# Attention probabilities turned by a DMA transpose, exponentials kept in PSUM, three rotating pairs of score banks

### What is the reference?

```python
# x: (2, 1024, 512) f32; 32 heads, nope 128, rope 64, v 128; q_lora 192, kv_lora 64
q = rms_norm(x @ wq_a.T) @ wq_b.T            # per head: 128 nope + 64 rope, rope part rotated
kv = x @ wkv_a.T                             # latent 64 + shared rope key 64
k_nope, v = split(rms_norm(kv_c) @ wkv_b.T)
scores = (q_nope . k_nope + q_pe . k_pe) * scale, causal mask
probs = softmax(scores)                      # (2, 32, 1024, 1024)
attn = (probs @ v) @ wo.T
x = x + layernorm(attn(layernorm(x)))
# FFN: base product 512x512 + bias, rank-64 LoRA, 16 experts, top 2 of a router
x = x + layernorm(ffn(layernorm(x)))
```

### What does the change do?

1. The 128x128 transposes of the probabilities leave TensorE. ScalarE writes the exponentials back in place in PSUM, then copies them as the high f16 part (times 16384) to SBUF, and VectorE writes the low f16 part from the same banks; both are up to 1024 columns wide instead of 512. SyncE then issues one DMA transpose per score entry, of the high and low parts together (128 x 2048 f16, the last entry of a head 128 x 1024), into a ring of five buffers.
2. The two transpose banks become a third pair of score banks; entries rotate over three pairs, and a pair is free when the low part of its entry is written. The latent product of an entry is issued five entries later.
3. The turned sums and the late folding use the half of banks 6 and 7 that is idle at that point.
4. SBUF room for the rings comes from the split feed-forward weights: they are stored to HBM during the first batch entry's pairs, and loaded again at the end of each batch entry's pairs.

```diff
-AHEAD = 2
+SLOTS = 3
+LAG = 5
@@ ScalarE, one score entry
-                ins = act.activation(probs[:, e % 2, lo:hi], ps[:, bank:bank + 2, :].rearrange("p b s -> p (b s)")[:, lo:hi],
+                ins = act.activation(scores_of(e)[:, lo:hi], scores_of(e)[:, lo:hi],
                                      ACT.Exp, bias=nmax[:, k:k + 1], accum_out=rsum[:, a, i:i + 1])
-            ins.then_inc(probs_ready, 1)
+            ins.then_inc(exp_done, 1)
+            if not (first and b == 0 and a == 0):
+                act.wait_ge(parts_turned[j], head_no(b, p, a) * 16)
+            act.wait_ge(exp_done, s_no(b, p, e) + 1)
+            act.activation(parts[j][:, 0:cols], scores_of(e)[:, 0:cols], ACT.Copy,
+                           scale=PSCALE).then_inc(hi_ready, 1)
-                for n, _ in groups_of(e):
-                    act.wait_ge(turned, tg_no(b, p, first, n) + 1)
-                    act.activation(pT_h[:, n % PT_RING, :], ps[:, 4 + n % 2, :], ACT.Copy,
-                                   scale=PSCALE).then_inc(pT_hi, 1)
@@ VectorE
-        def low_parts(b, p, first, e):
-
-            for n, _ in groups_of(e):
-                dve.wait_ge(pT_hi, tg_no(b, p, first, n) + 1)
-                dve.scalar_tensor_tensor(out=pT_l[:, n % PT_RING, :], in0=ps[:, 4 + n % 2, :], scalar=PSCALE,
-                                         in1=pT_h[:, n % PT_RING, :], op0=ALU.mult,
-                                         op1=ALU.subtract).then_inc(pT_lo, 1)
+        def low_part(b, p, e):
+
+            if ENTRIES[e][0] == "S":
+                j, cols = ring_of(e), width_of(e)
+                dve.wait_ge(hi_ready, s_no(b, p, e) + 1)
+                dve.scalar_tensor_tensor(out=parts[j][:, cols:2 * cols], in0=scores_of(e)[:, 0:cols], scalar=PSCALE,
+                                         in1=parts[j][:, 0:cols], op0=ALU.mult, op1=ALU.subtract).then_inc(lo_ready, 1)
         def pair(b, p, first, last, fold):
             for e in range(NE):
-                if e + 1 in Q_SLOT and not last:
-                    a = ENTRIES[e + 1][1]
-                    exchange(p * 2 + (2 + a + b * NH), a)
-                ahead(b, p, e, last)
-                low_parts(b, p, first, e)
+                largest(b, p, e)
+                if e == 0 and not first:
+                    exchange(head_no(b, p, 1), 1)
+                if e == 1 and first:
+                    exchange(head_no(b, p, 1), 1)
+                if e - 1 == Q_SLOT[0] and not last:
+                    exchange(head_no(b, p + 1, 0), 0)
+                if e:
+                    low_part(b, p, e - 1)
@@ SyncE
+        def turn_parts(b, p, first, e):
+
+            j, s = ring_of(e), s_no(b, p, e)
+            if not (first and b == 0 and s < RINGS):
+                sp.wait_ge(weighed, s - (RINGS - 1))
+                sp.sem_inc(turn_passed, 1)
+            sp.wait_ge(lo_ready, s + 1)
+            sp.sem_inc(turn_passed, 1)
+            sp.dma_start_transpose(turned[j][:, :, :], parts[j][:, :]).then_inc(parts_turned[j], 16)
@@ TensorE
+            if e >= SLOTS or not first:
+                before = (e - SLOTS) % NE
+                of = p if e >= SLOTS else p - 1
+                if ENTRIES[before][0] == "S":
+                    pe.wait_ge(lo_ready, s_no(b, of, before) + 1)
+                elif not (last and e >= SLOTS):
+                    pe.wait_ge(q_copied, head_no(b, of + 1, ENTRIES[before][1]) + 1)
...
+            j, n = ring_of(e), width_of(e) // P
+            pe.wait_ge(parts_turned[j], (head_no(b, p, a) + 1) * 16)
+            for k, (i, blk) in enumerate(blocks_of(e)):
+                out = ps[:, 6 + a, i * KL:(i + 1) * KL]
+                hi, lo = turned[j][:, k, :], turned[j][:, n + k, :]
...
         def pair(b, p, first, last, fold):
             for e in range(NE):
...
-                for n, cols in groups_of(e):
-                    wait_free(b, p, first, n)
-                    turn(n, lambda k: probs[:, e % 2, cols.start + k * P:cols.start + (k + 1) * P])
...
+                issue(b, p, e, first, last)
+                if e >= LAG:
+                    weigh(b, p, first, e - LAG, fold)
+                elif not first:
+                    weigh(b, p - 1, False, e - LAG + NE, False)
@@ the end of a batch entry's pairs, SyncE
+            sp.dma_start(work[:, 8 * SEQ:].bitcast(F16)[:, 0:WAR + WB],
+                         split_weights[:, 0:WAR + WB]).then_inc(wb_reloaded, 16)
             sp.dma_start(base_b, io["base_b"].broadcast_to([P, HID])).then_inc(bias_loaded, 16)
+            sp.dma_start(we, split_weights[:, WAR + WB:]).then_inc(we_reloaded, 16)
```

More of the change, by code:

```diff
@@ L81, in tiles_of, with width_of @@
     return out
[L84 to L99, removed]
+def width_of(e):
+    return len(blocks_of(e)) * P
+RINGS = len(TILES)
 LOW_HALF, HIGH_HALF = slice(ROPE, ROPE + ROPE // 2), slice(ROPE + ROPE // 2, P)
-PT_RING = 4
-assert FOLD == 2 and NE % 2 == 0 and len(TG) % PT_RING == 0
+assert FOLD == 2 and NE % SLOTS == 0 and NE == 2 * (RINGS + 1)
 class InOrder:
@@ L224, in build, with pair_of_parts @@
     late = fold_staging(*(of_pairs(half, PAIRS - 2, SEQ) for half in range(2)))
+    def pair_of_parts(half, first, n, cols):
+        return of_pairs(half, first, n * BANK).bitcast(F16)[:, 0:n * 2 * cols]
     RAW = PAIRS - 2 - GC
+    war_parts = pair_of_parts(0, 3, 1, KC * AR)
+    wb_parts = [pair_of_parts(half, 4, 2, HID) for half in range(2)]
+    we_parts = pair_of_parts(1, RAW, GC, HID)
     we_raw, wb_raw = of_pairs(0, RAW, GC * HID), of_pairs(1, PAIRS - 3 - KC, KC * HID)
     war_raw = of_pairs(1, PAIRS - 3, KC * AR)
+    war, wb, we = carve(work[:, 8 * SEQ:].bitcast(F16), WAR, WB, WE)
+    war_h, war_l = (tiles(x, KC) for x in carve(war, KC * AR, KC * AR))
+    wb_h, wb_l = (wb.rearrange("p (k n c) -> p k n c", n=2, c=HID)[:, :, n, :] for n in range(2))
+    we_h, we_l = (we.rearrange("p (k n c) -> p k n c", n=2, c=HID)[:, :, n, :] for n in range(2))
     px, pxn, pxT_h, pg, _ = carve(work, SEQ // P * HID, PG * HID, PG * HID // 2, PG * GC * P, SEQ // 2)
@@ L265, in build @@
         "half_filled", "half_copied", "half_swapped", "half_ready"))
[L267 to L270, removed]
+    scores_filled, query_filled, max_ready, exp_done, hi_ready, lo_ready, weighed = map(sem, (
+        "scores_filled", "query_filled", "max_ready", "exp_done", "hi_ready", "lo_ready", "weighed"))
+    turn_passed = sem("turn_passed")
+    parts_turned = [sem(f"parts_turned{j}") for j in range(RINGS)]
+    sums_turned, sums_hi, sums_lo, late_folded, late_hi, late_lo = map(sem, (
+        "sums_turned", "sums_hi", "sums_lo", "late_folded", "late_hi", "late_lo"))
+    weights_stored, wb_reloaded, we_reloaded = map(sem, ("weights_stored", "wb_reloaded", "we_reloaded"))
+    rinv_ready, o_ready, q_copied, q_swapped, q_step, q_ready = map(sem, (
+        "rinv_ready", "o_ready", "q_copied", "q_swapped", "q_step", "q_ready"))
     n_dve, r_dve, z_dve, n_act, z_act, p_x_loaded, p_wo, p_wo_read = map(sem, (
@@ L288, in s_no, with head_no, ring_of, scores_of @@
         return p * NS + (b * NS * PAIRS + n_scores(e))
[L290 to L309, removed]
+    def head_no(b, p, a):
+        return p * 2 + (b * NH + a)
+    def ring_of(e):
+        return n_scores(e) % RINGS
+    def scores_of(e):
+        bank = 2 * (e % SLOTS)
+        return ps[:, bank:bank + 2, :].rearrange("p b s -> p (b s)")
     def each_pair(eng, b, run):
@@ new lines, in pair, with load_part @@
+        def pair(b, p, first, fold):
+            n = 0
+            for e, (kind, a, _) in enumerate(ENTRIES):
+                if kind == "S":
+                    if fold and a == 1:
+                        if n == 0:
+                            sp.wait_ge(late_lo, p * 2 + 2)
+                        load_part(p + (EARLY + 1), n)
+                        n += 1
+                    turn_parts(b, p, first, e)
+        def load_part(u, n):
+            wqn, wk, wqp, wv, wot = late
+            if n == 4:
+                sp.dma_start(wqp[:, :, :, :], io["wqp"][:, :, ds(u * FOLD, FOLD), :]).then_inc(late_loaded, 16)
+                return
+            dst, src = ((wqn, io["wqn"]), (wk, io["wk"]), (wv, io["wv"]), (wot, io["wot"]))[n]
+            sp.dma_start(dst[:, :, :], src[:, ds(u * FOLD, FOLD), :]).then_inc(late_loaded, 16)
@@ new lines, in store_weights, with some_pairs, pairs @@
+        def store_weights(at, parts_):
+            sp.dma_start(split_weights[:, at:at + parts_.shape[1]], parts_).then_inc(weights_stored, 16)
+        def some_pairs(b, first, end, fold):
+            if end - first == 1:
+                pair(b, first, first == 0, fold)
+                return
+            with sp.Fori(first, end) as p:
+                pair(b, p, False, fold)
+        def pairs(b):
+            some_pairs(b, 0, 1, b == 0)
+            if b:
+                some_pairs(b, 1, PAIRS, False)
+                return
+            some_pairs(b, 1, 3, True)
+            sp.wait_ge(ffn_w_split, 1 + KC)
```

(151 more changed lines are left out.)

133 lines of the change are left out of this document (57 added, 76 removed).

### What did one profiled run look like?

The page is one execution under the profiler, slowest core; times in us unless marked ns, Lnnn a source line. Parts: engine busy times, 40 slices in busy tenths (PEclk is TensorE's granted clock), DMA queues, the critical chain, the costliest instruction groups (busy, mean ns, idle before and its releaser), DMA issues.

```text
span 1553.8 us, 39945 instructions
## 1 busy us (share of the span) xinstructions
PE 1465.3 (94%) x15152; PEld 1001.8 (64%) x15152; DVE 1132.1 (73%) x2112; ACT 971.4 (63%) x2187; POOL 775.8 (50%) x408
## 2 busy tenths in 40 slices
PE   6799999999999999999987999999999999999996
PEld 4466666666666667645544777777777777764553
DVE  6788877878787878445577778878878878844555
ACT  5677777777777778421126777877877877832111
POOL 3477777756565656000001766766766766700000
PEclk9999999999999999999998999999999999999999
DMA  5200000000000000100010000000000000010000
GB/s 178 82 29 27 27 27 27 27 27 27 27 27 27 27 27 2 32 31 15 26 62 14 2 1 0 0 0 0 0 0 0 0 0 0 0 45 18 15 13 27
DMA packets 24021, 35.67 MB, mean 23 GB/s; under 512 B 2592, under 2 KB 11808, under 8 KB 23968
## 3 DMA queue, kind: packets, MB, share of 16 engines
q1 hardware_dynamic: 23968, 34.94, 7.1%
HBM read 30.74 MB, written 4.19 MB: 22 GB/s over the span
## 4 chain that ended last, share of the span: by engine, by line
PE 46%; issue 31%; DVE 14%; ACT 4%; POOL 4%; DVEq 1%; DMA 0%; ACTq 0%; POOLq 0%
PE ps L1188 13%; PE ps L1180 8%; PE ps L1165 4%; PE ps L1168 4%; PE ps L1169 4%; DVE work L923 3%; PE ps L1206 2%; PE ps L1208 2%; PE ps L1207 2%; DVE nmax L867 2%; DVE work L888 2%; ACT work L655 2%; PE ps L1088 2%; PE ps L1167 1%; POOL work L509 1%
## 5 line engine op out<-in xcount | busy, mean ns | idle before, releaser
L923 DVE SCALAR_TENSOR_TENSOR work<-ps,work 128x512 f16<-128x512 f32 x576 | 372.7, 684 | 181.3 <-ACT work L655 179.3
L655 ACT ACTIVATE work<-ps 128x512 f16<-128x512 f32 x576 | 322.8, 604 | 172.5 <-PE ps L1188 166.5
L635 ACT ACTIVATE work<-ps,nmax 128x1024 f32<-128x1024 f32 (+7 forms) x512 | 378.1, 750 | 75.2 <-DVE nmax L867 75.1
L1188 PE MATMUL ps<-ident,work 128*128 128x128 f32 x2560 | 359.6, 277 | 28.2 <-DVE wq L847 23.8
L867 DVE TENSOR_REDUCE nmax<-ps 128x1 f32<-128x1024 f32 (+7 forms) x512 | 367.5, 749 | 21.2 <-PE ps L1169 18.2
L1188 PEld LDWEIGHTS ps<-ident,work 128*128 128x128 f32 x2560 | 293.0, 141 | 100.4 <-DVE wq L847 27.7
L434 POOL TENSOR_TENSOR work<-work,sin_d 64x1024 f32<-64x1024 f32 x62 | 146.0, 2355 | 361.7 <-DVE work L888 188.1
L1165 PE MATMUL ps<-akT,work 128*128 128x512 f16 (+3 forms) x768 | 254.1, 331 | 14.3 <-ACT work L635 9.7
L1168 PE MATMUL ps<-akT,work 128*128 128x512 f16 (+3 forms) x768 | 253.5, 330 | 0.0
L1169 PE MATMUL ps<-akT,work 128*128 128x512 f16 (+3 forms) x768 | 253.5, 330 | 0.0
L1206 PE MATMUL ps<-lat,work 128*128 128x64 f16 x2304 | 235.3, 193 | 1.4 <-DVE work L923 1.4
(11 more groups left out here) (173 smaller groups left out, 2275.1 us busy)
## 6 DMA issues: line engine op xcount, KB each, us to landing
big<-in_wot SPq DMA_DIRECT2D x14, 512.0 KB, 3.9
big<-in_x SPq DMA_DIRECT2D x4, 1024.0 KB, 6.8
work<-in_x SPq DMA_DIRECT2D x8, 512.0 KB, 5.1
out<-work SPq DMA_DIRECT2D x8, 512.0 KB, 2.8
big<-in_wqn SPq DMA_DIRECT2D x14, 256.0 KB, 2.5
big<-in_we SPq DMA_DIRECT2D x1, 2048.0 KB, 10.4
big<-in_wqp SPq DMA_DIRECT2D x14, 128.0 KB, 4.6
work<-in_wot SPq DMA_DIRECT2D x2, 512.0 KB, 8.7
```

The source lines that it names most:

```text
L635: ins = act.activation(probs[:, e % 2, lo:hi], ps[:, bank:bank + 2, :].rearrange("p b s -> p (b s)")[:, lo:hi], ACT.Exp, bias=nmax[:, k:k ...
L655: act.activation(pT_h[:, n % PT_RING, :], ps[:, 4 + n % 2, :], ACT.Copy, scale=PSCALE).then_inc(pT_hi, 1)
L923: dve.scalar_tensor_tensor(out=pT_l[:, n % PT_RING, :], in0=ps[:, 4 + n % 2, :], scalar=PSCALE, in1=pT_h[:, n % PT_RING, :], op0=ALU.mult, ...
L1188: ins = pe.transpose(ps[:, 4 + n % 2, k * P:(k + 1) * P], src(k), ident[:, :])
```

### How fast was the old version?

| | value |
|---|---|
| median time | 1557.62 us |
| span of the profiled execution | 1553.8 us |
| PE busy | 1465.3 us (94%) |
| VectorE (DVE) busy | 1132.1 us (73%) |
| ScalarE (ACT) busy | 971.4 us (63%) |
| GpSimd (POOL) busy | 775.8 us (50%) |
| DMA moved | 35.67 MB, mean 23 GB/s |

### What was predicted before the run?

The prediction took TensorE to bound the head pairs (509 of 520 us busy). From 1558 us it took 80 for 32 pairs at 2.5 us each, added 10 for the ends, giving 1488, named 1490; range 1430 to 1640.

### What happened to the run time?

The edit cost 0.53% of the run time.

The changed kernel takes 1566.28 us (median of 4, 1563.92 to 1569.13) against 1558.05 us before: ratio 1.0053, 95% interval 1.0041 to 1.0064, so 0.5% slower. The forecast was 1490.

The account below looks back on a forecast made before the run.

Parts of the forecast that it names:

- TensorE stops being the limit: In head pairs, 72 of 80 f32 transposes leave TensorE, which loses some 8 to 10 us a pair and no longer binds.
- A pair falls from 33 to 30.4 us, by the loop over the query's rotation and by the handing between ScalarE and VectorE: Rotation, scores, maximum and exchange make one head 14.5 to 15 us; the in-order ScalarE-VectorE handing gives about the same; 30.4 expected.
- 2.5 us a pair, taken for all 32 pairs from a window of the second batch entry: Over all 32 head pairs, a saving of 2.5 us each was to give about 80 us.
- Ten us at the ends: The later drain and the reloaded weights at both ends were to give back about 10 us.
- The DMA transpose as the way to the other side, where one of 4.2 us would set 38 us a pair: Nine full-size transposes a pair pass one queue; 4.2 us each would mean about 1720 us; chance of slower 0.33.

### Why was the prediction wrong?

The main cause of the outcome is the late folding of weights inside 14 pairs of the first batch entry, and in it one load that lands late. Left out, folding saves 88.1 us in the changed kernel (1566.28 to 1478.14 us) and 53.5 us in the kernel before (to 1504.39), so the change makes it 34.6 us dearer, and without it the change is 1.7% faster. With only the five weight loads issued together, as the kernel before does, the changed kernel takes 1536.63 us, 29.7 less and 1.4% faster than before; the folding then costs it 58.5 us, close to the 53.5. Issued one ahead of each transpose, the last load stands behind transposes, of which the last alone holds SyncE for 3.27 us, and TensorE waits 7.8 us in three pairs for it to land.

- **TensorE stops being the limit.** Right: it is 192 us less busy, and the end does not move with it. That is 6.0 us a pair, where the forecast had 8 to 10.
- **A pair falls from 33 to 30.4 us, by the loop over the query's rotation and by the handing between ScalarE and VectorE.** Right in mechanism, for pairs without folding: 30.5 us when TensorE keeps its full clock. Of the two heads of such a pair one is set by the rotation. In these rows of the changed kernel (GpSimd, TensorE and VectorE in order of time) the rotation ends at 1110.22 us and the scores start 0.14 us later, though the low part that frees their banks had ended at 1109.37; the loop from rotation to rotation is 15.0 us, the sum of 14.5 to 15 as forecast:

```profile
1098.95 2.35 POOL L506 TENSOR_TENSOR work<-work,sin_d 64x1024 f32<-64x1024 f32 x1 [5.94 <-DVE work L959]
...
1108.09 2.13 POOL L513 TENSOR_TENSOR work<-work 128x1024 f16<-128x1024 f32 x1
1110.36 0.38 PE L1249 MATMUL ps<-akT,work 128*128 128x512 f16 x1 [0.33 <-DVE work L995]
1111.91 1.22 DVE L939 TENSOR_REDUCE nmax<-ps 128x1 f32<-128x1024 f32 x1 [1.64 <-PE ps L1253]
1113.17 0.69 DVE L959 COPY work<-work 32x1024 f32<-32x1024 f32 x1
1113.93 2.36 POOL L506 TENSOR_TENSOR work<-work,sin_d 64x1024 f32<-64x1024 f32 x1 [3.72 <-DVE work L959]
```

The other head takes 15.5 us. Its scores start 0.57 us after the rotation, behind TensorE's query and latent product without idle time, and this query had waited 1.94 us for the low part that frees its banks. So the handing over the banks sets this head, and a slower query makes it longer. Over all pairs 30.4 us was too little, as the next point shows.
- **Nothing was said of the clock.** Waits of 1.8 to 1.9 us for free score banks come ahead of the queries, two in each pair; in 12 of the last 28 queries of the second batch entry the matmuls then take up to 0.63 in place of 0.38 us, and such pairs take up to 33.4 us (one of them at a granted clock of 0.90). Six added matmuls in one of the two waits left 1 of 28 such queries, most pairs at 30.5 us in the fastest execution, and the kernel at 1555.37 us, 10.9 less. Without folding the pairs averaged 31.2 us: about 50 us saved over both batch entries, not 80.
- **The step that failed: 2.5 us a pair, taken for all 32 pairs from a window of the second batch entry.** From first to last query copy the second batch entry became 19.0 us shorter and the first 10.0 us longer, where the forecast took some 40 off each. The first batch entry's pairs took 36.8 to 38.3 us before, with folding, and 37.4 to 41 after. The prediction gave folding no price in the new order, though the diff moved its loads and its bank. The rotation does not set these pairs: GpSimd waits 8 us for each query in three of them, against 4.6 in the second batch entry. The waits point to the loop of ScalarE, VectorE and the score banks instead, to which the work of these two for the folding adds. With the loads together and the value half of the folding left out the pairs still took 37.5 us (1551.55 us): the query half's 3.5 us on VectorE hold back the low part that frees the banks, TensorE idles 5.5 us and comes back at half clock. Of the 3.5 us 2.2 are VectorE waiting beside GpSimd (last section); no run took this out.
- **Ten us at the ends.** Undersized: 1.0 + 8.6 + 8.9 = 18.5 us, and 24 without folding. At the end of the kernel the last head is normalised at 1389.6 us in place of 1379.6, as its latent products follow five entries late. The bias row that the residual waits for lands 8 us later: SyncE reaches it 4.7 us later, and its load then takes 3.3 us more to land, behind the first of the reloaded weights.
- **The DMA transpose as the way to the other side, where one of 4.2 us would set 38 us a pair.** Wrong as a step: one takes 4.4 us from issue to landing, but they overlap, pairs of 30.5 us hold the equal of nine, and SyncE waited for work 70.6 of 200 us. The transposes cost time through their neighbours, the loads that SyncE issues in order with them.

The sum, from medians and profiled spans together: 30 us for the pairs (50 saved, not 80), about 14 for the ends (24 lost, not 10) and 35 for the folding are 79 us, against 76 us missed.

Two attempts to win time back lost it. With the latent product ahead of the query the kernel took 1647.37 us; in the second batch entry the product waited once a pair 2.7 us for the low part of the turned sums and 1.2 us for the transpose, with the query behind it. With the value half of the folding one entry later it took 1586.3 us, for a reason that was not isolated.

The Trainium skill's page "Advanced Engine Details and Errata", section "X-Bar Transpose (TRN2)", expects 350 to 400 GB/s of transposes. Here the DMA moved 149 GB/s at 79% busy in 200 us of them, by estimate 149 / 0.79 = 189 GB/s while busy, so the measurement decides.

### What carries over to other kernels?

When an engine is relieved, price the next limit for every stage apart: side work that was cheaper on the old limit's schedule (53.5 us here) can sit on the new loop (88.1 us). Before a queue that issues transfers in order is given long ones, ask which short transfer behind them has a deadline, and issue that one first. Time saved on TensorE can come back as idle time between matmul groups, and some of it as half clock.

### What did the runs show of the hardware?

- TensorE's clock: of 14 queries behind an idle 1.94 us in the changed kernel 8 held matmuls at half clock and 6 ran at full clock; with six matmuls added in the pair's other wait it was 1 of 14 behind the same 1.94 us. So the idle time just ahead does not decide alone. Behind an idle 5.5 us, in the kernel with the loads together and without the value half, the query held half-clock matmuls in each of 13 pairs.

```profile
1057.63 0.61 PE L1264 MATMUL ps<-akT,wq0h 128*128 128x512 f16 x1 [1.94 <-DVE work L995]
...
1060.48 0.38 PE L1264 MATMUL ps<-akT,wq0h 128*128 128x512 f16 x1
```

The query ran some 2.6 us at a granted clock of 0.50 (1057.60 to 1060.20 us), 0.63 us a matmul at 1.2 GHz, and then at 0.38, the full 2.4.

- VectorE's low part of a folded weight with both inputs in SBUF takes 0.34 us undisturbed, and up to 2.1 us beside GpSimd. In the changed kernel, VectorE, then GpSimd:

```profile
488.29 1.95 DVE L920 SCALAR_TENSOR_TENSOR wq0l<-big,qscale,wq0h 128x128 f32 x1
490.26 0.36 DVE L920 SCALAR_TENSOR_TENSOR wq<-ps,qscale,wq 64x128 f32 x1
490.53 1.92 DVE L920 SCALAR_TENSOR_TENSOR wq<-big,qscale,wq 64x128 f32 x1
```

```profile
488.20 1.89 POOL L511 TENSOR_TENSOR work<-work,one 128x1024 f16<-128x1024 f32 x1
490.17 2.12 POOL L513 TENSOR_TENSOR work<-work 128x1024 f16<-128x1024 f32 x1
```

Each of the two slow ones ends about 0.15 us after the GpSimd operation that had begun before it; the one whose input lies in PSUM (0.36 us) ran beside GpSimd unhindered. The Trainium skill's page "SBUF — State Buffer", section "SBUF: two separate sides", describes this: a VectorE operation with two SBUF inputs and a GpSimd operation that reads SBUF take a shared port pair in turn, each for its whole length. These rows agree. The kernel before paid it as well: 0.34 us for one of the two and 2.09 for the other in each folding, where TensorE was the limit. In the changed kernel the two took 0.71 and 0.79 us in the median of 14 foldings, and with the five loads issued together 1.21 and 1.68, so how much is paid follows from where the folding falls beside the rotation.
